# Gate and up products in split single-pass form from the third expert slot on, with a reordered beginning

### What is the reference?

```python
x = x + attention(layernorm(x))     # q, k, v = silu(x W); chunks of 128 tokens; gated, normalised by head; Wo
h = layernorm(x).reshape(-1, 256)
route = sigmoid(h @ router_w)
best, p = argmax(route, axis=1), max(route, axis=1)
for e in range(8):
    y = (silu(h @ gate_w[e]) * (h @ up_w[e])) @ down_w[e]
    out = out + where(best == e, y, 0.0)
x = x + (out * p).reshape(x.shape)
```

### What was edited?

Four things change together.

- From slot 2 on (SPLIT = 2), gate and up are computed as three F32R passes: ScalarE copies the slot's gate and up weights to a high part (g_high, u_high), VectorE subtracts to get the low part (g_low, u_low), and the same is done for the slot's rows (xsT_out, xs_low). One buffer each, w_hi and w_lo of the attention, holds the parts, so that a high part waits for the product of the slot before. Down and the transposes stay float32.
- In the beginning, log_decay is loaded as one row and spread by TensorE; g2's copies too; the decay table is made and masked in halves; the first normalised rows come from VectorE (first_rows); loads and constants are in another order; the first block's products are in another order, with small products (warm_up) between them.
- In the attention loop gT and ogT have one buffer instead of two, and some steps move by one place.
- TensorE's register loads of a slot's weight address stand ahead of the waits.

```diff
@@ buffers @@
-        w_hi = sb("w_hi", [P, KC, 2 * D + VR], F32R)
+        w_hi = sb("w_hi", [P, KC, max(2 * D + VR, F * 2)], F32R)
-        xsT = [gT[i][:, :, 0:P] for i in range(2)]
+        xsT = [q2[:], kd[:].rearrange("p (c t) -> p c t", c=KC)]
+        wx_hi, wx_lo = [w[:].rearrange("p c e -> p (c e)")[:, 0:GU] for w in (w_hi, w_lo)]
+        xs_hi, xs_lo = [[b[:, :, i * P:(i + 1) * P] for i in range(2)] for b in (xT, xT_low)]
...
@@ ScalarE @@
+            act.dma_start(ld_one[:, :], log_decay.rearrange("(a h) -> a h", a=1)).then_inc(sem("ld_in"), 16)
+            act.dma_start(w_g1[:, :, :], wg1.rearrange("(c p) k -> p c k", p=P)).then_inc(sem("w_g1_in"), 16)
+            act.dma_start(w_g2, wg2).then_inc(sem("w_g2_in"), 16)
-            act.dma_start(w_raw[:, :, 2 * D:3 * D], wv.rearrange("(c p) e -> p c e", p=P)).then_inc(sem("w_v_in"), 16)
-            for i in range(P // HD):
-                act.dma_start(w_g2[i * HD:(i + 1) * HD, :], wg2).then_inc(sem("w_g2_in"), 16)
...
+            def g_high(s):
+                if s.known() and s.index() == SPLIT:
+                    reached(act, "v_ps", 2 * NP)
+                    act.wait_ge(sem("w_exp"), 16 * 3 * E)
+                held["w"] = weights_of(act, nc.scalar.value_load, s)
+                freed(act, "gate2_ps", s, back=1)
+                nc.scalar.activation(wx_hi[:, 0:KC * F], w_exp[:, bass.ds(held["w"], KC * F)], ACT.Copy).then_inc(sem("g_high"), 1)
+
+            def u_high(s):
+                freed(act, "up_ps", s, back=1)
+                nc.scalar.activation(wx_hi[:, KC * F:GU], w_exp[:, bass.ds(held["w"] + KC * F, KC * F)], ACT.Copy).then_inc(sem("u_high"), 1)
...
-            expert_pipeline(act, [(hT_out, -1), (h_silu, 0), (x1_out, 0), (xsT_out, 1)])
+            expert_pipeline(act, [(g_high, 1), (hT_out, -1), (h_silu, 0), (xsT_out, 1), (u_high, 1), (x1_out, 0)])
...
@@ VectorE @@
+            def first_rows():
+                reached(dve, "ln1_pow", 1)
+                reached(dve, "ln1_mv", 1)
+                for t in range(2):
+                    ins = nc.vector.tensor_scalar(xn[0][:, t, :], xin[0][:, t, :], mv1[0][:, t, 0:1], rs1[0][:, t:t + 1],
+                                                  ALU.subtract, ALU.mult)
+                ins.then_inc(sem("xn_first"), 1)
...
+            def xs_low(s):
+                ready(dve, "xsT", s)
+                freed(dve, "up_ps", s)
+                nc.vector.tensor_tensor(xs_lo[s.half], SB[3][:, 0:D].rearrange("p (c t) -> p c t", c=KC),
+                                        xs_hi[s.half].bitcast(F32), ALU.subtract).then_inc(sem("xs_low"), 1)
+            def g_low(s):
+                held["w"] = weights_of(dve, nc.vector.value_load, s)
+                ready(dve, "g_high", s, extra=-SPLIT)
+                nc.vector.tensor_tensor(wx_lo[:, 0:KC * F], w_exp[:, bass.ds(held["w"], KC * F)],
+                                        wx_hi[:, 0:KC * F].bitcast(F32), ALU.subtract).then_inc(sem("g_low"), 1)
+
+            def u_low(s):
+                ready(dve, "u_high", s, extra=-SPLIT)
+                nc.vector.tensor_tensor(wx_lo[:, KC * F:GU], w_exp[:, bass.ds(held["w"] + KC * F, KC * F)],
+                                        wx_hi[:, KC * F:GU].bitcast(F32), ALU.subtract).then_inc(sem("u_low"), 1)
...
+            clear_values()
+            widen_ld()
             ln1_stats(0)
-            decay_log()
+            decay_log(0)
+            repeat_blocks()
+            decay_log(1)
+            head_constants()
+            first_rows()
+            split_narrow()
+            split_queries_keys(0)
+            split_queries_keys(1)
+            x_low(0)
+            split_values()
             ln1_stats(1)
...
+            g_low(slot(2))
             residual(NP - 1, 1)
+            xs_low(slot(2))
+            hidden(slot(1))
+            choose(NP - 1)
+            keep_few(slot(1))
             early_table(12)
...
+            u_low(slot(2))
             late_table()
+            g_low(slot(3))
+            xs_low(slot(3))
             hidden(slot(2))
             keep_few(slot(2))
             combine(slot(1))
...
-            expert_pipeline(dve, [(hidden, 0), (keep_few, 0), (combine, -1)])
+            expert_pipeline(dve, [(g_low, 1), (xs_low, 1), (hidden, 0), (keep_few, 0), (combine, -1), (u_low, 1)])
...
@@ TensorE @@
+            def warm_up(i):
+                pe.wait_ge(sem("ident"), 1)
+                for k in range(2):
+                    nc.tensor.matmul(AO1[:, 0:P], ident[:], ident[:], start=True, stop=True)
...
+            def split_passes(dst, s, cols, low_ready):
+                for c in range(KC):
+                    nc.tensor.matmul(dst, xs_hi[s.half][:, c, :], wx_hi[:, cols(c)], start=(c == 0), stop=False)
+                ready(pe, "xs_low", s, extra=-SPLIT)
+                for c in range(KC):
+                    nc.tensor.matmul(dst, xs_lo[s.half][:, c, :], wx_hi[:, cols(c)], start=False, stop=False)
+                low_ready()
+                for c in range(KC):
+                    ins = nc.tensor.matmul(dst, xs_hi[s.half][:, c, :], wx_lo[:, cols(c)], start=False, stop=(c == KC - 1))
+                return ins
...
             def gate2(s):
+                w = None if split(s) else weights_of(pe, nc.tensor.value_load, s)
                 ready(pe, "xsT", s)
                 freed(pe, "sg", s, back=1)
-                w = weights_of(s)
+                if split(s):
+                    ready(pe, "g_high", s, extra=-SPLIT)
+                    split_passes(SB[0], s, lambda c: slice(c * F, (c + 1) * F),
+                                 lambda: ready(pe, "g_low", s, extra=-SPLIT)).then_inc(sem("gate2_ps"), 1)
+                    return
...
             up2(slot(0))
+            xs_turn(slot(1))
             ranks(NP - 2)
-            xs_turn(slot(1))
             root_turn(NP - 1)
             gate2(slot(1))
             h_turn(slot(0))
             attn_out(NP - 1, 0)
+            up2(slot(1))
             attn_out(NP - 1, 1)
-            up2(slot(1))
             down(slot(0))
             xs_turn(slot(2))
+            gate2(slot(2))
             ranks(NP - 1)
-            gate2(slot(2))
             h_turn(slot(1))
             counts()
```

More of the change, by code:

```diff
@@ L133, in lightning_block @@
         kT = [sb(f"kT{i}", [P, KC, N]) for i in range(2)]
-        gT = [sb(f"gT{i}", [P, KC, N]) for i in range(2)]
+        gT = sb("gT", [P, KC, N])
         vx = [sb(f"vx{i}", [P, 2, H // 2, 2, 2 * HD]) for i in range(2)]
@@ L138, in lightning_block @@
         probs = [sb(f"probs{i}", [P, KC, HPC, P]) for i in range(2)]
-        ogT = [sb(f"ogT{i}", [P, KC, N]) for i in range(2)]
+        ogT = sb("ogT", [P, KC, N])
         sqT = sb("sqT", [P, KC, N])
@@ L237, in lightning_block, with split, weights_of @@
         FIRST = EARLY + 1 + (EARLY + 1) % 2
+        SPLIT = 2
+        def split(s):
+            return not s.known() or s.index() >= SPLIT
+        def weights_of(eng, value_load, s):
+            if s.known():
+                eng.wait_ge(sem("slot_w"), 1 if s.index() < EARLY else 2)
+            settle(eng)
+            return value_load(slot_w[0:1, bass.ds(s.index(), 1)], min_val=0, max_val=(E - 1) * EW)
         assert (SLOTS - 1) % 2 == 0
@@ L359, in spans, with causal, clear_means @@
                                allow_small_or_imprecise_dtypes=True).then_inc(sem("spans"), 1)
[L361 to L368, removed]
+            def causal(c):
+                pool.wait_ge(sem("decay_exp"), c + 1)
+                part = decay[:, c * HPC:(c + 1) * HPC, :]
+                nc.gpsimd.affine_select(out=part, in_=part, compare_op=ALU.is_ge, fill=0.0, base=0,
+                                        pattern=[[0, HPC], [1, P]], channel_multiplier=-1).then_inc(sem("decay"), 1)
+            def clear_means():
                 nc.gpsimd.memset(head_mean[:], 0.0).then_inc(sem("hm_zeroed"), 1)
@@ L460, in store @@
                                         oob_is_err=False).then_inc(sem(f"stored{s.half}"), 16)
+            spans()
+            clear_means()
             heads_constants()
             ln1_root(0)
-            spans()
-            clear_values()
+            ln1_root(1)
+            causal(0)
+            causal(1)
+            table_constants()
             q_decayed(0)
-            ln1_root(1)
-            causal()
             ln1_root(2)
+            routing_constants()
             q_decayed(1)
[L470 to L474, removed]
-            for n in range(1, NP - 1):
-                ln2_root(n - 1)
[L477 to L482, removed]
+            for n in range(1, NP - 1):
+                q_decayed(n + 1)
+                if n - 2 >= 0:
+                    sort(n - 2)
+                token_numbers(n - 1)
+                if n + 2 < NP:
+                    ln1_root(n + 2)
+                ln2_root(n - 1)
+            sort(NP - 3)
+            token_numbers(NP - 2)
             ln2_root(NP - 2)
@@ L583, in logits_tanh, with decay_exp, exp_table @@
```

(133 more changed lines are left out.)

204 lines of the change are left out of this document (109 added, 95 removed).

### Where does the old version spend its time?

The page is one execution under the profiler, slowest core; times in us unless marked ns, Lnnn a source line. Parts: engine busy times, 40 slices in busy tenths (PEclk is TensorE's granted clock), DMA queues, the critical chain, the costliest instruction groups (busy, mean ns, idle before and its releaser), DMA issues.

```text
span 297.4 us, 6461 instructions
## 1 busy us (share of the span) xinstructions
PE 264.4 (89%) x1932; PEld 186.2 (63%) x1933; DVE 149.9 (50%) x452; ACT 114.6 (39%) x271; POOL 79.4 (27%) x159
## 2 busy tenths in 40 slices
PE   0278999999999999989688989999999999999970
PEld 0177888888787878776354546556655656565540
DVE  1885478888888888778535521212211321132120
ACT  0676335454545455431433322233224322432320
POOL 6216305060616161421107511121121112111211
PEclk9999999999999999999999999999999999999996
DMA  7900600717171770601102521111111020112000
GB/s 173 335 8 3 231 3 5 246 38 248 40 247 39 250 238 13 220 32 40 37 2 91 178 80 39 55 50 26 38 37 42 27 53 25 54 31 55 15 2 0
DMA packets 18968, 24.90 MB, mean 84 GB/s; under 512 B 2895, under 2 KB 13664, under 8 KB 18944
## 3 DMA queue, kind: packets, MB, share of 16 engines
q1 hardware_dynamic: 15184, 18.91, 20.5%
q0 software_dynamic: 2144, 4.99, 5.0%
q10 hardware_dynamic: 1616, 0.68, 0.8%
HBM read 19.05 MB, written 6.45 MB: 86 GB/s over the span
## 4 chain that ended last, share of the span: by engine, by line
PE 71%; issue 9%; DVE 6%; ACT 3%; ACTq 3%; DMA 2%; POOL 2%; SPq 2%; POOLq 0%; DVEq 0%
PE OT L1388 12%; PE S L1362 12%; PE S L1370 11%; PE S L1144 6%; PE S L1232 6%; PE AO L1292 4%; DVE probs L813 3%; PE XT L1144 3%; PE OT L1256 3%; PE S L1378 3%; ACTq L510 2%; PE XT L1270 2%; PE S L1352 2%; PE S L1188 2%; DMA vx<-sorted_rows 2%
## 5 line engine op out<-in xcount | busy, mean ns | idle before, releaser
L1005 DVE SCALAR_TENSOR_TENSOR probs<-S,vx,probs 128x512 f32<-128x512 f32 x23 | 17.3, 751 | 70.2 <-PE S L1370 69.2
L458 POOL DMA_INDIRECT out<-kT,tok_u x23 | 22.7, 988 | 101.9 <-DVE kT L1012 101.3
L1362 PE MATMUL S<-w_exp,gT 128*128 x92 | 44.3, 604 | 3.2 <-issue 2.3
L1388 PE MATMUL OT<-w_exp,qb 128*128 x184 | 44.0, 382 | 2.2 <-issue 2.2
L640 ACT ACTIVATE qb<-S 128x512 f32<-128x512 f32 x23 | 13.7, 597 | 81.1 <-PE S L1378 81.1
L1370 PE MATMUL S<-w_exp,gT 128*128 x92 | 43.4, 594 | 0.0
L813 DVE TENSOR_TENSOR probs<-S,decay 128x1024 f32<-128x1024 f32 x32 | 37.7, 1216 | 4.3 <-PE S L1232 4.3
L1388 PEld LDWEIGHTS OT<-w_exp,qb 128*128 128x128 f32 x184 | 33.2, 190 | 7.8 <-issue 4.2
L452 POOL DMA_INDIRECT sorted_rows<-pay,pos x16 | 16.4, 1025 | 44.8 <-DVE pos L914 41.5
L1362 PEld LDWEIGHTS S<-w_exp,gT 128*128 128x128 f32 x92 | 15.8, 189 | 18.2 <-issue 16.8
L1012 DVE SCALAR_TENSOR_TENSOR kT<-OT,few,xn 128x256 f32<-128x256 f32 x23 | 11.1, 483 | 24.8 <-PE OT L1388 24.8
(11 more groups left out here) (207 smaller groups left out, 454.2 us busy)
## 6 DMA issues: line engine op xcount, KB each, us to landing
w_exp<-in_L_ffn_gate_w SPq DMA_DIRECT2D x8, 512.0 KB, 3.7
w_exp<-in_L_ffn_up_w SPq DMA_DIRECT2D x8, 512.0 KB, 5.6
w_exp<-in_L_ffn_down_w SPq DMA_DIRECT2D x8, 512.0 KB, 7.1
vx<-sorted_rows SPq DMA_DIRECT2D x23, 134.0 KB, 2.1
xin<-in_L_attn_x SPq DMA_DIRECT2D x8, 256.0 KB, 2.9
sorted_rows<-pad_row POOLq DMA_DIRECT2D x5, 134.0 KB, 2.9
sorted_rows<-pad_row SPq DMA_DIRECT2D x4, 134.0 KB, 2.3
out<-kT,tok_u POOLq DMA_INDIRECT x23, 2.4
```

Of the source, the lines that this page charges most:

```text
L458: pool.indirect_dma_start(out=out_rows, out_offset=bass.IndirectOffsetOnAxis(ap=tok_u[s.half][:, 0:1], axis=0), in_=yo[s.half], in_offset= ...
L1005: nc.vector.scalar_tensor_tensor(out=hh[s.half], in0=SB[1], scalar=xs[s.half][:, ROOT:ROOT + 1], in1=sg[s.half], op0=ALU.mult, op1=ALU.mul ...
L1362: ins = nc.tensor.matmul(SB[0], xsT[s.half][:, c, :], w_exp[:, bass.ds(w + c * F, F)], start=(c == 0), stop=(c == KC - 1))
L1388: ins = nc.tensor.matmul(OT[:, 0:D], hT[s.half][:, c, :], w_exp[:, bass.ds(w + GU + c * D, D)], start=(c == 0), stop=(c == FC - 1))
```

### How long did it take before?

| | before |
|---|---|
| time, median of three runs | 300.58 us (299.87 to 301.35) |
| time of the profiled execution | 299.08 us |
| span of the profile | 297.4 us |
| TensorE matmul busy | 264.4 us (89%) |
| VectorE busy | 149.9 us (50%) |
| ScalarE busy | 114.6 us (39%) |
| GpSimd busy | 79.4 us (27%) |
| mean granted TensorE clock | 0.992 |

### What did the forecast say?

TensorE was taken to bound all stages except the first 13.7 us and a few handover waits. Beginning, attention loop, handover and slots summed as 300.6 - 6 - 1 + 1 - 13.5 = 281 us, range 274 to 288.

### Faster or slower?

Run time went down by 1.3%.

The change takes 296.51 us (median of four runs, 295.78 to 298.24) against 300.63 us, the median of four runs of the kernel before: ratio 0.987, interval 0.982 to 0.992. The forecast was 281 us, 274 to 288. The profiled executions differ by less than the medians (298.24 us after, spans 296.6 and 297.4), since the profiled one of after is the slowest of its four runs. In the rounds of the experiments the kernel before took 299.81 or 299.92 us, 0.7 to 0.8 us less than here, so kernels of different rounds are compared by their ratios.

A forecast was written before the change was run, and what follows sets the result against it.

The forecast's parts named there:

- The beginning gains 6 us: Before the first scores: first transpose near 9 us, first scores near 19.5, about 6 us gained.
- The attention loop gains 1 us: Attention loop over the blocks: reordered little, counted as 1 us gained.
- The handover loses 1 us, because low passes and a later rank product delay the table and the padding: Attention to expert slots: g_low, xs_low and later rank product delay slot table and padding writes gating slot 5; 1 us lost.
- A slot gains 0.75 us, eighteen times: Slots behind slot 5: gate and up save 0.47 us each, 0.75 kept per slot, 13.5 us over eighteen.
- strongest way to the other side: Slots: high parts, low parts and row reload set a 6.4 us period, costing 11 us: 306 us; slower given 0.05.
- VectorE and ScalarE fit into the period: Slots: VectorE adds two 1.23 us passes to about 4.4 us in a 5.0 period, ScalarE two of 1.0 to 1.2.

### Why was the prediction wrong?

The main cause: the change gained 4.4 us in its beginning and 5.4 us in slots 6 to 22 (a slot is 128 rows of one expert), and lost 8.8 us in the handover, from the last block of the attention to slot 6, where the prediction had 1 us. The last block starts 3.1 us earlier than before, slot 6 is transposed 5.7 us later. Three edits that leave the beginning and the split of slots 6 to 22 as they are (no split before slot 6, the old order of steps at the end of the attention, and down's address loaded earlier in the loop over slots) bring the kernel to 282.75 us, 0.943 of the time before.

- *The beginning gains 6 us.* Right: first transpose at 8.37 us (forecast near 9, before 13.74), first scores at 19.91 (forecast 19.5, before 25.76). Of these 5.9 us, 4.4 are left at block 1. One reading was off, which no term of the sum uses: ScalarE's queue went from thirteen transfers to six, not from sixteen small ones to four.
- *The attention loop gains 1 us.* Wrong, and small: between blocks 1 and 7 it lost 1.4 us. No run took that apart.
- *The handover loses 1 us, because low passes and a later rank product delay the table and the padding.* This is the step that failed: the low passes did delay the padding, but the term was mis-sized by almost 8 us, and the way was another. The table only lost the lead of the last block, its rows were ready at 165.37 us (165.29 before), and the padding waited for its place in SyncE's queue, not for the table. Two parts and a multiplier were seen.
  - The split passes of the early slots: slot 3's low pass of 1.23 us, with its address load and the low pass of the slot's rows, went ahead of slot 2's hidden values on VectorE. TensorE waited 1.71 us for the rows' low pass. Through the rows kept of slot 2, the load of slot 4 and SyncE's in-order queue the passes delayed the padding writes from 168.17 to 170.48 us, and TensorE waited 2.40 us for slot 5. With the split from slot 6 on, the stretch from slot 2 to slot 6 took 25.9 us instead of 32.0 and the kernel 291.18 us. With the padding writes alone put ahead of slot 4's load it took 292.35 us, the passes unchanged.
  - The reordered end of the attention: the step that places rows was put behind two decay products of 1.2 us on VectorE, and TensorE's count of rows waits for it; the second scores, which wait for both decay products, went ahead of a product with the values. TensorE idled 1.98 us in one piece. With the old order alone slot 0 came 1.8 us earlier and the kernel took 291.97 us (ratio 0.977 against 0.987), part of it by the clock.
  - The clock added to both. It was granted at 1.2 GHz for 13.7 us of the handover, each time behind an idle stretch of TensorE: gate of slot 0 takes 3.2 us from start to start, where 1.8 was its time before. The prediction priced a wait by its length alone. Two pairs of runs price the clock. Two kernels with the same products in the same order up to slot 5 took 17.5 us from slot 0 to slot 2 with a stretch of 3.4 us at 1.2 GHz and 15.8 without. Behind the same wait for slot 5, 3.4 us more at 1.2 GHz made slot 6 1.5 us later. The first stretch, at 133 us, cost nothing that shows: slot 0 came 8.5 us behind the idle stretch with it, 8.8 and 8.9 us in two kernels with the same order and no fall there. By these prices the clock is some 4.7 us of the 8.8 (an estimate: 1.7, and 1.5 twice). The Trainium skill, "TensorE: Matmul & The Clock Gate", section "What's actually happening", says that the throttled state is the default and activity lifts it. The traces agree in that the clock fell only behind idle stretches: it is 1.00 through the handover before and with the three edits together, 0.91 on the mean with the change. They also show that an idle stretch is not always followed by a fall, and no run shows when it is.
- *A slot gains 0.75 us, eighteen times.* It gained 0.34 (5.88 to 5.54), and behind slot 5 come seventeen slots. The gain fell short for two reasons.
  - The saving was mis-read: the busy time of the four records of a plain gate (1.88 us, in which the end of the last overlaps the next step) was set against a 1.41 us piece of the chain of waits. By starts, gate takes 1.72 us before (1.82 in some slots) and 1.59 after: its three pairs of passes take 0.66, 0.46 and 0.47 us from start to start. Gate and down together save 0.31 us, the turning of the hidden values and up together 0.32 us.
  - A chain came to light behind the shorter products: rows land, TensorE's sequencer, which has stood at the wait for them, then loads down's address, and down starts 1.5 us after the landing, with 0.47 us of idle TensorE in the slot that was read, in about every second slot in varying size. With that one address load put ahead of the wait a slot took 5.27 us, which is 4.3 us in the sixteen from slot 6 to slot 22, and the kernel 290.80 us. The prediction had the reload of rows in its strongest way to the other side, at 6.4 us; what it did not see was the address load in the chain. That load had been moved ahead of the wait for hidden values, but it stayed behind the wait for rows.
- *VectorE and ScalarE fit into the period.* Right: the passes measured 1.22 and 1.06 us, and at 5.27 us a slot they still do not set the pace.

Without any split, and the rest of the change in place, the kernel took 296.39 us, as with it. There a slot took 5.82 us, so that 4.5 of the 5.4 us of the later slots are the split's, and slot 6 began 4.9 us earlier: what the later slots earned was paid back in full by the early ones. The share of the clock in the 8.8 us stays an estimate, since no run held the clock and kept the waits.

### What carries over to other kernels?

Where one stage drains while another begins, price new work by the queue that it delays: one pass of 1.2 us on VectorE, ahead of a step that a DMA queue waits for, became 2.3 us there with its address load and the short pass that goes with it, a wait of 2.4 us on TensorE and then a stretch at half clock. When products on TensorE get shorter, look at what its sequencer does behind its last wait: an address load that was hidden by long products comes to light, and one line that moves it ahead of the wait was worth 0.27 us in each slot. Compare the work of two forms by the distance of starts, not busy time against a piece of the chain. Before an edit is credited with a run's gain, look where the clock fell in that run: here the half clock behind one and the same idle stretch came in one run and not in another, and that alone was worth 1.7 us.

### What was not expected of the hardware?

- A register load on TensorE's sequencer, from its start to the first product that uses it, took 1.05 us (255.446 to 256.49), of which the read was 0.50 us; in other slots the read took 0.30 to 0.54 us.
- In a kernel whose TensorE is busy 90% of its span, idle stretches of 1.41 to 2.44 us were followed by 3.4 to 6.8 us at 1.2 GHz. Not each time: the idle stretch of 1.98 us near 130 us stands in five kernels, and the clock fell behind it in two of their profiles (the change, and the split from slot 6 on). With the old order at the end of the attention, 1.55 us of idle time ahead of slot 0's gate were followed by no fall, nor were the 1.60 us there before the change. What decides it stays open.
- A pair of split passes over 512 columns took 0.46 to 0.47 us between starts, but the first pair after a float32 product 0.55 (up) to 0.66 us (gate). What makes the difference was not tried.
